# Attention on eight cores: outputs three pairs behind, fewer rounds of row sums, and their inverse by way of DRAM

## The edit

- Outputs (the product with V) run three pairs behind the scores instead of two, and ten buffers of exponentials replace six.
- Row sums are taken once every six pairs instead of every two.
- The diagonal pairs are reordered, the tiles of block B alone come ahead of the selected ones in each group of four, and the selection of queries and the evictions move to other places of VectorE's order.
- The squares of both halves of Q are normed together, by two matmuls into the score slot ring after pair 6 of the head before, instead of half by half in Q's own bank.
- The row sums are copied out, written to DRAM, read back as 32 x 128, added and inverted on VectorE, written to DRAM again and read back broadcast to 128 partitions. The four combining matmuls and ScalarE's Ln and Exp go.
- The projection starts four output blocks instead of two before the last head's normalisation; the residual's buffers are used in rotated order, and the loads of the fifth block on wait for that normalisation.

```diff
-NPB = 6
+NPB = 10
+LAG = 3
+NRB = 6
...
+    lrow_d = nc.dram_tensor('lrow_d', [2, 8, 512], F32, kind='Internal').ap()
+    linv_d = nc.dram_tensor('linv_d', [2, TOWN], F32, kind='Internal').ap()
...
-        csq = WC.al('csq', [128, 512], BF16)
-        lhi = WC.al('lhi', [128, 512], BF16)
-        llo = WC.al('llo', [128, 512], BF16)
+        csq = WC.al('csq', [128, TOWN], BF16)
+        l_sb = WC.al('l', [128, 512], F32)
+        lt_sb = WC.al('lt', [32, 4 * 32], F32)
+        lr_sb = WC.al('lr', [32, 32], F32)
...
+        def ev_of(m):
+            return ev[(m + 4) % NEV]
...
+        pairs = [diag[4], diag[5]] + diag[0:4]
...
+        o_last = {5: 'A', 9: 0, 13: 1, 15: 'B', 17: 2}
+        o_first = {0: 'B', 2: 'A', 8: 0, 12: 1, 16: 2}
+        QA = {2: (0, 2), 3: (2, 4), 4: (4, 7), 5: (7, 10), 6: (10, 13), 7: (13, 16)}
+        QB = {9: (0, 2), 10: (2, 4), 11: (4, 6), 12: (6, 8), 13: (8, 10), 14: (10, 11), 15: (11, 13), 16: (13, 15), 17: (15, 16)}
+        JN = 6
...
-            def q_norm(g, half):
-                e.wait_ge(S['q_out'], 2 * (2 * g + half) + 2)
-                mm(q_bank.get((g, half), b_q)[:, 0:512], onb_sb, csq, True, True).then_inc(S['qn_pe'], 1)
+            def q_norm(g):
+                e.wait_ge(S['q_out'], 4 * g + 4)
+                if g:
+                    e.wait_ge(S['exp'], (g - 1) * NPR + JN)
+                else:
+                    e.wait_ge(S['k_out'], 4 * NCK)
+                for u in range(2):
+                    i = mm(b_s[n_slot(g)][:, u * 512:(u + 1) * 512], onb_sb, csq[:, u * 512:(u + 1) * 512], True, True)
+                i.then_inc(S['qn_pe'], 1)
...
+                    e.wait_ge(S['qn'], 1)
+                elif j == JN + 1 and h + 1 < NH:
                     e.wait_ge(S['exp'], n)
+                elif j == JN + 2 and h + 1 < NH:
+                    e.wait_ge(S['qn'], h + 2)
                 else:
                     e.wait_ge(S['exp'], n - 1)
...
-                if j % 2 == 1:
-                    row_sums(h, j // 2)
+                if j % NRB == NRB - 1:
+                    row_sums(h, j // NRB)
 
             def row_sums(h, rnd):
                 if rnd == 0:
                     if h:
-                        e.wait_ge(S['l_split'], 2 * h)
+                        e.wait_ge(S['l_sb'], h)
                     else:
                         e.wait_ge(S['q_out'], 7)
-                for jj in (2 * rnd, 2 * rnd + 1):
-                    ps = p_sb[(h * NPR + jj) % NPB]
-                    for u, (kt, src, off, cols, q0, _, sel) in enumerate(pairs[jj]['tiles']):
-                        g = 2 * (jj % 2) + u
-                        i = mm(b_l[32 * g:32 * g + 32, q0:q0 + cols], lsel_sb[:, 32 * sel:32 * sel + 32],
-                               ps[:, off:off + cols], rnd == 0, rnd == NRD - 1)
+                for t in range(2 * NRB):
+                    jj, u, g = rnd * NRB + t // 2, t % 2, t % 4
+                    kt, _, off, cols, q0, _, sel = pairs[jj]['tiles'][u]
+                    i = mm(b_l[32 * g:32 * g + 32, q0:q0 + cols], lsel_sb[:, 32 * sel:32 * sel + 32],
+                           p_sb[(h * NPR + jj) % NPB][:, off:off + cols],
+                           rnd == 0 and t < 4, rnd == NRD - 1 and t >= 2 * NRB - 4)
                 i.then_inc(S['l_pe'], 1)
-
-            def combine(h):
-                r = c_slot(h)
-                e.wait_ge(S['exp'], (h + 1) * NPR + 3 if h + 1 < NH else NH * NPR - 1)
-                e.wait_ge(S['l_split'], 2 * h + 2)
-                for u in range(2):
-                    mm(b_s[r][:, u * 512:(u + 1) * 512], lab_sb[:, u * 128:(u + 1) * 128], lhi, True, False)
-                    i = mm(b_s[r][:, u * 512:(u + 1) * 512], lab_sb[:, u * 128:(u + 1) * 128], llo, False, True)
-                i.then_inc(S['comb'], 1)
...
                     if m == 0:
-                        e.wait_ge(S['qn'], 2 * NH)
-                    elif m == 1:
-                        e.wait_ge(S['acc'], 5 * NH - 1)
+                        e.wait_ge(S['q_out'], 4 * NH)
+                    elif m < 4:
+                        e.wait_ge(S['exp'], NH * NPR)
+                    elif m == 4:
+                        e.wait_ge(S['xres'], 1)
+                    elif m == 5:
+                        e.wait_ge(S['acc'], 5 * NH)
                     else:
                         e.wait_ge(S['xres'], m - 1)
...
                         q_mm(g, 1, *QB[j])
-                    if g < NH and j == 11:
-                        q_norm(g, 0)
-                    if h + 1 < NH and j == 1:
-                        q_norm(h + 1, 1)
-                    if j >= 2:
-                        outputs(h, j - 2)
+                    if j >= LAG:
+                        outputs(h, j - LAG)
                     elif h:
-                        outputs(h - 1, NPR - 2 + j)
-                    if h and j == 3:
-                        combine(h - 1)
+                        outputs(h - 1, NPR - LAG + j)
+                    if j == JN and h + 1 < NH:
+                        q_norm(h + 1)
+            outputs(NH - 1, NPR - 3)
+            o_mm(0, 0, 6)
             outputs(NH - 1, NPR - 2)
             outputs(NH - 1, NPR - 1)
-            o_mm(0, 0, NH - 1)
-            combine(NH - 1)
-            o_mm(1, 0, NH - 1)
+            o_mm(0, 6, NH - 1)
+            for m in range(1, 4):
+                o_mm(m, 0, NH - 1)
...
+            def q_norm(g):
+                qm = qmx[g % 2]
+                e.wait_ge(S['qn_pe'], g + 1)
+                e.reduce_max(qm[:, 0:1], b_s[n_slot(g)][:, 0:TOWN], axis=AXX).then_inc(S['qn'], 1)
+                e.wait_ge(S['qn'], g + 1)
+                e.tensor_mul(qm[:, 2:3], qm[:, 0:1], kmax[:, g // 4:g // 4 + 1]).then_inc(S['qb_ve'], 1)
...
-            def l_split(h):
+            def l_copy(h):
                 e.wait_ge(S['l_pe'], (h + 1) * NRD)
                 if h:
-                    e.wait_ge(S['comb'], h)
-                e.tensor_copy(lhi, b_l[:, 0:512]).then_inc(S['l_split'], 1)
-                e.wait_ge(S['l_split'], 2 * h + 1)
-                e.tensor_tensor(llo, b_l[:, 0:512], lhi, op=ALU.subtract).then_inc(S['l_split'], 1)
+                    e.wait_ge(S['dL'], 16 * h)
+                e.tensor_copy(l_sb, b_l[:, 0:512]).then_inc(S['l_sb'], 1)
+
+            def l_recip(h):
+                e.wait_ge(S['dT'], 16 * (h + 1))
+                if h:
+                    e.wait_ge(S['dI'], 16 * h)
+                e.reduce_sum(lr_sb, lt_sb.rearrange('p (g c) -> p c g', g=4), axis=AXX).then_inc(S['l_rec'], 1)
+                e.wait_ge(S['l_rec'], 2 * h + 1)
+                e.reciprocal(lr_sb, lr_sb).then_inc(S['l_rec'], 1)
 
             def normalise(h):
-                e.wait_ge(S['rl'], 2 * h + 2)
+                e.wait_ge(S['dB'], 16 * (h + 1))
...
+                    if j == 0 and 2 <= h + 1 < NH:
+                        q_evac(h + 1, 1)
+                    if j == 3 and h:
+                        o_evac(h - 1, 2)
                     if j < NMK:
                         masks(h, j)
+                    if j == 0 and h:
                         o_evac(h - 1, 'B')
+                    if j == 4 and h:
+                        l_copy(h - 1)
+                    if j == JN and h + 1 < NH:
+                        q_norm(h + 1)
+                    if j == 8 and g < NH:
                         q_evac(g, 0)
+                    if j == 9:
+                        o_evac(h, 'A')
+                    if j == 9 and h + 1 < NH:
                         q_bound(h + 1)
+                    if 9 <= j < 12 and h + 1 < NH:
+                        q_select(h + 1, j - 9)
+                    if j == 10 and h:
+                        l_recip(h - 1)
+                    if j == 13:
+                        o_evac(h, 0)
+                    if j == 16 and h:
                         normalise(h - 1)
+                    if j == 17:
+                        o_evac(h, 1)
...
-            def combine(h):
-                e.wait_ge(S['comb'], h + 1)
-                if h:
-                    e.wait_ge(S['norm'], h)
-                act(rl_sb, b_s[c_slot(h)][:, 0:1024], AF.Ln).then_inc(S['rl'], 1)
-                e.wait_ge(S['rl'], 2 * h + 1)
-                act(rl_sb, rl_sb, AF.Exp, scale=-1.0).then_inc(S['rl'], 1)
...
+            for h in range(NH):
+                if h == 11:
+                    for m in range(NEV // 2):
+                        xo_load(m)
+                e.wait_ge(S['l_sb'], h + 1)
+                e.dma_start(out=lrow_d[h % 2], in_=l_sb[0:128:16, :]).then_inc(S['dL'], 16)
+                e.wait_ge(S['dL'], 16 * (h + 1))
+                if h:
+                    e.wait_ge(S['l_rec'], 2 * h - 1)
+                e.dma_start(out=lt_sb.rearrange('p (g c) -> p g c', g=4),
+                            in_=lrow_d[h % 2].rearrange('(g u) n -> g (u n)', u=2).rearrange('g (p c) -> p g c', c=32)
+                            ).then_inc(S['dT'], 16)
+                e.wait_ge(S['l_rec'], 2 * h + 2)
```

(151 more changed lines are left out.)

46 lines of the change are left out of this document (11 added, 35 removed).

## The computation

```python
x = x + attn(layernorm(x))
x = x + ffn(layernorm(x))

def attn(x):
    q = (x @ wq + bq).reshape(B, S, HKV, G, D)     # H=16, HKV=4, D=128
    k = (x @ wk + bk).reshape(B, S, HKV, D)
    v = (x @ wv + bv).reshape(B, S, HKV, D)
    scores = einsum('bqhgd,bkhd->bhgqk', q, k) / sqrt(D)
    weights = softmax(where(causal, -1e9, scores))
    return einsum('bhgqk,bkhd->bqhgd', weights, v).reshape(B, S, H * D) @ wo + bo
```

## Where the time went without the edit

| | |
|---|---|
| time, median of 3 runs | 2507.53 us (2505.83 to 2507.74) |
| the profiled execution | 2505.11 us, span 2503.6 us |
| TensorE busy, whole span | 2357.3 us, 94% |
| TensorE, VectorE, ScalarE busy from 600 to 700 us (attention) | 88.4, 49.1, 66.6 us |
| granted TensorE clock from 600 to 700 us | 1.00 |
| one head on the chain of waits, same eviction at 498.65 and 529.70 us | 31.0 us |
| chain of waits, whole span | TensorE 84%, VectorE 5%, DMA 4%, issue 3%, ScalarE 3% |
| the two ScalarE passes behind the last head (848.38 and 849.50 us) | 1.03 and 1.07 us |
| loads of the residual (256 KB), median to landing over the span | 3.6 us |
| stores of the residual (256 KB), median to landing over the span | 2.8 us |

### Profiler output for the unedited kernel

How to read it: one execution, slowest core, us unless ns; L and a number is a source line. 1 busy time by engine, 2 the same in 40 slices (tenths; PEclk the granted TensorE clock), 3 DMA queues, 4 the chain that set the end, 5 groups by cost and what they waited for, 6 DMA issues and landing times.

```text
span 2503.6 us, 31818 instructions; the slowest of 8 cores (2495.2 to 2503.6 us)
## 1 busy us (share of the span) xinstructions
PE 2357.3 (94%) x11348; PEld 1018.7 (41%) x11348; DVE 823.8 (33%) x1503; ACT 625.1 (25%) x788; POOL 78.3 (3%) x148
## 2 busy tenths in 40 slices
PE   5599998888888889999999999999999999999999
PEld 2234433333333334444444444444444444444444
DVE  3142245554545314433333333111233333333111
ACT  3144426666666523211111111000011111110000
POOL 1000000000000000000000000000000000000000
PEclk9799999999999989999999999999999999999999
DMA  9503211011133573042234432877244322443863
GB/s 159 93 13 64 43 17 18 18 18 18 18 72 60 101 182 114 9 95 57 48 74 80 80 59 36 168 165 177 61 80 80 61 53 50 78 76 64 182 156 92
DMA packets 58343, 193.44 MB, mean 77 GB/s; under 512 B 11304, under 2 KB 15912, under 8 KB 50000
## 3 DMA queue, kind: packets, MB, share of 16 engines
q0 software_dynamic: 23808, 139.99, 31.7%
q1 hardware_dynamic: 34384, 51.41, 6.6%
HBM read 306.18 MB, written 25.18 MB: 132 GB/s over the span
## 4 chain that ended last, share of the span: by engine, by line
PE 84%; DVE 5%; DMA 4%; issue 3%; ACT 3%; DVEq 0%; SPq 0%; ACTq 0%; POOL 0%; POOLq 0%
PE pq L336 84%; DMA gl_rtok<-rst_d 2%; ACT wc_p L1209 2%; DMA dw_ev<-xo_oc 1%; DVE wc_qv L933 1%; DMA wkv_wk<-wk_h 1%; DVE wc_q L900 0%; DVE wc_qv L929 0%; DVE wc_acc L965 0%; DVE wc_lhi L974 0%; DVE wc_csq L905 0%; DVE wc_p L946 0%; DVE gl_qmx L909 0%; ACT gl_qmx L1209 0%; ACT wc_rl L1209 0%
## 5 line engine op out<-in xcount | busy, mean ns | idle before, releaser
L336 PE MATMUL pq<-dv_xln,dw_wsl 128*128 128x512 bf16 x3584 | 810.1, 379 | 0.1
L336 PEld LDWEIGHTS pq<-dv_xln,dw_wsl 128*128 128x128 bf16 x3584 | 350.2, 98 | 424.4 <-issue 3.5
L1209 ACT ACTIVATE ds_s<-pq 128x512 bf16<-128x512 f32 x224 | 122.2, 595 | 1132.0 <-PE pq L336 1132.0
L336 PE MATMUL pq<-dx_x2s,dw_wsl 128*128 128x512 bf16 x1792 | 390.4, 379 | 1.7 <-DVE ds_x L1144 1.4
L1209 ACT ACTIVATE wc_p<-pq,gl_nb 128x1024 bf16<-128x1024 f32 (+4 forms) x288 | 293.8, 1041 | 134.3 <-PE pq L336 132.7
L1144 DVE TENSOR_TENSOR ds_x<-ds_s,pq 128x512 bf16<-128x512 bf16 x108 | 74.3, 688 | 650.5 <-PE pq L336 639.2
L336 PEld LDWEIGHTS pq<-dx_x2s,dw_wsl 128*128 128x128 bf16 x1792 | 175.0, 98 | 214.2 <-issue 4.1
L336 PE MATMUL pq<-wc_p,pp_V 128*128 128x512 bf16 (+3 forms) x576 | 163.0, 365 | 17.9 <-DVE wc_p L946 11.1
L336 PE MATMUL pq<-dp_c,dw_wsl 128*128 128x512 bf16 x512 | 149.5, 379 | 1.7 <-DVE dp_d L1102 1.7
L1175 DVE TENSOR_TENSOR dx_stg<-pq,dx_stg 128x512 f32<-128x512 f32 x64 | 41.5, 687 | 331.3 <-PE pq L336 305.3
L336 PE MATMUL pq<-pp_xlnown,wc_wq 128*128 128x512 bf16 x512 | 142.8, 383 | 0.0
(11 more groups left out here) (164 smaller groups left out, 1635.5 us busy)
## 6 DMA issues: line engine op xcount, KB each, us to landing
dw_wsl<-w_h POOLq DMA_DIRECT2D x56, 1216.0 KB, 9.3
dw_wsl<-w2b_h POOLq DMA_DIRECT2D x16, 960.0 KB, 10.4
dw_wsl<-w2a_h POOLq DMA_DIRECT2D x16, 896.0 KB, 8.8
wa_xr<-x_tiles POOLq DMA_DIRECT2D x6, 2048.0 KB, 41.4
wc_wq<-wq_h POOLq DMA_DIRECT2D x16, 512.0 KB, 5.1
dw_ev<-xo_oc SPq DMA_DIRECT2D x32, 256.0 KB, 3.6
wo_w<-wo_h POOLq DMA_DIRECT2D x16, 512.0 KB, 13.8
xres_d<-dw_ev SPq DMA_DIRECT2D x32, 256.0 KB, 2.8
```

The lines of the kernel that those rows point to most:

```text
L336: return e.matmul(out, w, x, start=start, stop=stop, skip_group_check=True)
L1209: return e.activation(out=out, in_=src, func=func, **kw)
```

## On the chip

The edit saved 2.5% of the run time.

The changed kernel takes **2443.48 us** (2442.74 to 2445.33, three runs) against 2507.53: a ratio of 0.975, 95% interval 0.9731 to 0.9769, so 64 us less. The profiled execution has a span of 2441.9 us on its slowest core, again core 1.

What follows compares the result with a forecast made beforehand. TensorE was taken to bound the attention heads, though not full, with waits for VectorE. Gains of 70 + 2 us less 16 us of costs gave 56 us, so 2452 us was predicted, range 2430 to 2486.

Steps and rivals of the forecast that it cites:

- The gain per head: Attention stage, heads with Q work: 5 us counted of 6.0 us a head; fourteen heads give 70 us.
- Four parts: Head with Q work: squares' wait 2.6 us, masks and evictions 1.3, row-sum rounds 1.2, combining matmuls 0.9; together 6.0.
- The cut: Head with Q work: 5 us counted instead of 6.0, since the Q norm now borrows a score slot.
- the row sums' term: TensorE in attention: 0.2 us lost a round, nine rounds before and three after, so 1.2 us a head.
- The weights in the way: While weights stream in, transfers take about 10 us; VectorE may be blocked in two heads, 8 us back.
- The tail: Behind the last head: four DMA hops replace two ScalarE passes, 8 us more.
- The last two heads: Last two attention heads, paced by ScalarE: 2 us gained.
- The way to the other side: Every head: VectorE held about 6 us by its hops, gain gone, tail makes it 2520 us; slower given 0.06.

## Looking back

### Why the prediction came out right, and which terms were off

**The main cause.** The kernel is 64 us faster because a head with Q work takes 25.3 us instead of 31.3 (means over twelve heads and eight cores). From 450 to 640 us TensorE was idle for 23.7 of 190 us before and for 3.2 after; per head that is 3.9 us against 0.4, and the remaining 2.5 us are TensorE work that went. The largest part of the idle time was the wait of the matmul that norms Q for Q's squares on VectorE: 22.7 us from 360 to 640 us, 2.5 us a head, before, and none after. Waits for masks and evictions were 9.2 us there, 1.0 a head, and are 1.7, 0.2 a head. The forecast had TensorE as the bound with waits for VectorE in it, and this mechanism was right: 2452 us was said, 2443 measured.

**The gain per head, said 5 us, was 6.0.** Four parts had been added up to 6.0 and 1.0 cut off for a possible new wait, since the norm of Q now borrows a score slot. That wait did not appear: TensorE waits for exponentials only 0.5 us in some eleven heads. The cut was the mis-sized term. Undone singly in the changed kernel, the parts cost per head:

| part put back (us a head) | said | measured |
|---|---|---|
| Q norms half by half, right behind their evictions, and Q's matmuls where they were | 2.6 | 2.4 |
| row sums every two pairs | 1.2 | 2.2 |
| the combining matmuls, Ln and Exp instead of DRAM | 0.9 | 1.6 |
| outputs two pairs behind instead of three | 1.3 | 0.7 |

These are not the prices of the steps that the forecast listed, and they add up to 6.8 and not to 6.0, because each undone part makes a wait that the kernel before had not, or had in another place. With the norms put back, and with outputs two pairs behind, the wait stands behind VectorE's own wait for the inverse to come back from DRAM (3.5 us a head), so that 2.4 comes near 2.6 reads as chance; the 2.5 us of waits that went are the better measure. With row sums every two pairs, TensorE waits 1.4 us a head for the copy of the last head's sums out of their bank, which the forecast had not seen, and 0.8 us is left for six more rounds; with the combining matmuls, 0.9 us is TensorE's and the rest waits on ScalarE. The new order of the diagonal pairs, of the selections and of the evictions, and the ten buffers, were not undone by themselves, so what they give within the 6.0 us is not shown. Of the row sums' term, 0.2 us lost in a round was read from the distance between starts, and the trace after shows the same: a round of twelve 32-column matmuls takes 0.52 + 0.77 us from the outputs to the scores, where the same work at the pace of plain pairs would be 0.43 + 0.65, an estimate from their starts. The page "TensorEngine Tiling (Array Packing)" of the Trainium skill, section "Key Properties", says that a change of tiling mode drains TensorE. The trace agrees in kind, by these 0.2 us.

**The weights in the way, said 8 us, cost 19 and 3 more in the tail.** This was the term that was furthest off. The row sums go to DRAM, back, to DRAM again and back broadcast, four dependent transfers (hops) a head. It was right that hops beside streaming output weights hold VectorE; the forecast put it at 4 us in each of two heads, less than one transfer of 10 us, and did not work that figure out. The hops are a chain and the first three were slowed: 6.1, 9.5 and 5.5 us in the second-last head, where they take 2.0, 1.7 and 1.3 us on quiet queues (the first by SyncE's issues at 409.32 and 411.31 us). The broadcast, issued at 740.64 us when the DMA engines' busy share had fallen to 0.19, took 4.4 us for 4.3. VectorE stood 8.8 us at the sum and 7.9 us at the normalisation, and TensorE behind it. In the last four heads TensorE waited 19.2 us for evictions, and 3.6 us in the run with the loads cut, so these waits are 16 of the 19 us; what TensorE's clock adds stands in the last section. With the output weights cut to a sixteenth, the two heads that had taken 57.8 us took 50.6, the last two 43.5 instead of 55.4, and the tail 16.0 instead of 18.7, 21.8 us in all. "DMA: Bandwidth & Descriptors" of the Trainium skill, section "Queues, rings and completion order", has each DMA engine take turns between its queues, a packet at a time. The trace agrees as far as it shows: a hop of 16 KB on another queue took 9.4 us beside 512 KB loads and 1.7 us (median) without them.

**The tail, said 8 us, was 8.2** (18.7 for 10.5 us from the last scores to the last normalisation), 2.7 of it from the same loads: the first hop took 4.9 us there. **The last two heads, said 2 us faster,** were 7.8 us slower; with the loads cut they are 4.1 us faster than before, so the gain is there and lies under the contention.

**The sum**, from the measured parts: 72.3 us in twelve heads, 12.3 in the next two without contention (62.9 - 50.6), 4.1 in the last two, less 19.1 of contention in these four and 8.2 in the tail: 61.4 us. The first stretch, ahead of the heads, adds 2.0, which the change does not explain, and the rest takes 0.6: 62.8 us by the mean core, 64 by the slowest. The gain had been put 17 us too low (72 for 88.7) and the cost 11 us too low (16 for 27.3), and that these two errors cancel in part, so that the total came out so near, is luck.

**The way to the other side**, the forecast's strongest rival, had VectorE held about 6 us by its hops in every head. One half of it happened: VectorE does wait 3.5 us a head for the broadcast (34.8 us in ten heads), and TensorE does not. With the Q norms put back right behind their evictions, the same wait of VectorE does reach TensorE, 2.6 us a head.

**Did the DRAM path pay?** Probably, but by little: with the old inversion in all heads but the last the kernel takes 2455 us, and the interval of its ratio (0.9762 to 0.9797) overlaps a little with that of the changed kernel (0.9731 to 0.9769). The path saves 1.6 us in each of twelve heads, 19 us, and gives 13 us back in the four that share the queues with the output weights. Whether other times for those loads would keep both was not tried, nor the old inversion in the last head alone, where the hops stand in the tail of 8.2 us.

### What to carry to other kernels

Where one engine is the bound, list per round of the loop each wait of that engine and the distance between starts at each change of form, and add them: here the list said 6.0 us and 6.0 us came, with its largest term, 2.6 us of waits for the squares, at 2.5 by the traces. Then ask of every operation that waits for a DMA inside an in-order engine what stands behind it in that engine's order: on quiet queues the slack covers it, and in the few rounds where bulk loads run, a chain of dependent hops can grow at several links (three of four here, 25 us for 9), so price it by the chain and not by one transfer. An undone part can cost more than it saved when it was added, or cost it by another wait, so look at which wait comes back before the price is believed.

### What had not been expected of the hardware

After its waits in the second-last head, TensorE came back at half pace: at 747.93 us, after 5.53 us of idle time, pairs of 512-column matmuls started 0.85 us apart for 0.43 us elsewhere, and from 748 to 753 us the granted clock was 0.50, which is the 1.2 GHz level:

```profile
748.00:753.00 5.00, 5.00 (x21) 1.35 (x22) 2.37 (x5) 1.11 (x1) 0.00 (x0) 0.50 0.00 0
```

The busy share of 5.00 of 5.00 us hides it; the clock column and the distance between starts show it. From 450 to 640 us, where TensorE hardly waits, the clock is 1.00. This is a part of what the held-up hops cost: in the four heads beside them the granted clock was 0.94 (653 to 711 us) and 0.88 (711 to 769 us), where the kernel before has 1.00 in the same heads (732 to 842 us), and so has the changed kernel with the old inversion in all heads but the last, though the same weights stream there. Each microsecond's busy time times what the clock lacks of 1.00 adds up to about 6.5 us, and to 3.0 us with the output weights cut to a sixteenth; these are estimates.
